# A Perceiver block on one core: identity products during the first load, high parts first, a value tile between the x transposes and the query products, and the first quad's keys split by chunks

## The edit

- TensorE makes ten products of the identity with itself before the first key product; their result is overwritten.
- The high part of the first context chunk is cast on GpSimd, that of Wk stays on ScalarE. For each slice the four high x high products come first, then the four with Wk's low part, then the four with the context's low part; in the last slice they go tile by tile.
- Wv is split in four slices, high on ScalarE and low on VectorE, and the first value tile waits slice by slice.
- x is loaded before Wq. The rows of x are transposed after the third value tile of the first chunk, and the fourth value tile stands between them and the query products. Wq's parts and the split of the second chunk are moved to other places in the order of ScalarE and VectorE.
- The value tile that was projected whole in front of the first quad becomes four filler steps; the fillers now go over eleven slots.
- The first 1536 keys of a batch's first quad are split before the last chunk's keys are ready, the last 512 after them.
- The sums of the ternary weights go to a free half bank instead of one of the ring.

```diff
@@ -53,7 +53,9 @@
 SLOTS_OF_QUAD = QUAD * HALVES
 TURN_LATER = 2
 WEIGH_LATER = 2
-FILLERS = (2, 1, 2, 1, 2, 1, 2, 1, 2, 2)
+FILLERS = (2, 2, 2, 2, 2, 2, 2, 2, 2, 1, 1)
+WARMING = 10
+EARLY_KEYS = KEYS - CHUNK
 SUMS_AT = 5
 
 
@@ -260,9 +262,11 @@
         attended_in = events("attended_in", ["wo", "before", "all"], 16)
         ternary_in = events("ternary_in", ["recurrence"], 16)
 
-        parts_split = events("parts_split", ["wv", *(("x", t) for t in range(B)), "wq", "q"])
-        slice_high, slice_low = (events(name, [*((k, part) for k in range(DT) for part in ("wk", "ctx")), "wq"])
-                                 for name in ("slice_high", "slice_low"))
+        parts_split = events("parts_split", ["wq", *(("x", t) for t in range(B)), "q"])
+        slice_high = events("slice_high", [*((k, part) for part in ("wk", "wv") for k in range(DT)), "wq"])
+        first_ctx_high = events("first_ctx_high", range(DT))
+        slice_low = events("slice_low", [*((k, part) for k in range(DT) for part in ("wk", "ctx")),
+                                         *((k, "wv") for k in range(DT))])
         ctx_split = events("ctx_split", range(1, B * CHUNKS))
         key_order = [(b, c, m) for b in range(B) for c in range(CHUNKS) for m in range(DT)]
         value_order = [(b, kt) for b in range(B) for kt in range(KTILES)]
@@ -303,7 +307,7 @@
 
 
         scores, work = Ring((0, 1, 2)), Ring((3, 4, 5, 6))
-        quad_out = psum[:, 7, 0:P]
+        quad_out, mean_out = psum[:, 7, 0:P], psum[:, 7, P:2 * P]
 
         def pair_bank(p):
             return 3 + 2 * (p % 2)
@@ -360,7 +364,7 @@
 
         def fillers(b):
 
-            tiles = [("values", VTILES * (CHUNKS - 1) + t) for t in range(1, VTILES)] + [("keys", DT - 1)]
+            tiles = [("values", VTILES * (CHUNKS - 1) + t) for t in range(VTILES)] + [("keys", DT - 1)]
             steps, at = [(tile, k) for tile in tiles for k in range(DT)], 0
             for count in FILLERS:
                 yield steps[at:at + count]
@@ -392,12 +396,12 @@
                 half, t = kt // VTILES % 2, kt % VTILES
                 if ks[0] == 0:
                     w, free = work.take(("values", b, kt), values_copied(b, kt))
-                    if b == 0 and kt == 0:
-                        pe.wait_ge(*parts_split.at("wv"))
                     if free:
                         pe.wait_ge(*free)
                 w = work.of["values", b, kt]
                 for k in ks:
+                    if b == 0 and kt == 0:
+                        pe.wait_ge(*slice_low.at(k, "wv"))
                     ch, cl = ctx_part[:, half, 0, k, t * P:(t + 1) * P], ctx_part[:, half, 1, k, t * P:(t + 1) * P]
                     pe.matmul(psum[:, w, :], ch, wv_hi[:, k, :], start=(k == 0), stop=False)
                     pe.matmul(psum[:, w, :], ch, wv_lo[:, k, :], start=False, stop=False)
@@ -408,22 +412,20 @@
             def join_sums(b):
                 window = WINDOWS[b]
                 columns = len(window.sums)
-                w, free = work.take(("mean", b), mean_ready.at(b))
                 pe.wait_ge(*weights_summed.at(b))
-                pe.wait_ge(*free)
-                pe.matmul(psum[:, w, 0:columns], ones[:, :], wsum[:, 0:columns], start=True,
+                pe.matmul(mean_out[:, 0:columns], ones[:, :], wsum[:, 0:columns], start=True,
                           stop=True).then_inc(*sums_joined.made(b))
 
-            def project_queries():
+            def turn_x():
                 for t in range(B):
                     w, free = work.take(("x", t), parts_split.at("x", t))
-                    if t == 0:
-                        pe.wait_ge(*constants.at("ident"))
                     pe.wait_ge(*row_normed.at(0, t))
                     pe.wait_ge(*free)
                     for k in range(DT):
                         mm = pe.transpose(psum[:, w, k * P:(k + 1) * P], x_in[:, t, k * P:(k + 1) * P], ident[:, :])
                     mm.then_inc(*x_turned.made(t))
+
+            def project_queries():
                 banks = []
                 for g in range(DT):
                     w, free = work.take(("q", g), q_scaled.at(g))
@@ -524,17 +526,32 @@
                 add_attention(b, b)
 
             def project_first_keys():
+                pe.wait_ge(*constants.at("ident"))
+                for _ in range(WARMING):
+                    pe.matmul(psum[:, 0, 0:P], ident[:, :], ident[:, :], start=True, stop=True)
                 banks = [work.take(("keys", 0, 0, m), keys_copied.at(0, 0, m))[0] for m in range(DT)]
-                for k in range(DT):
+                high = lambda k, m: wk_hi[:, k, m * P:(m + 1) * P]
+                low = lambda k, m: wk_lo[:, k, m * P:(m + 1) * P]
+                for k in range(DT - 1):
+                    ch, cl = ctx_part[:, 0, 0, k, :], ctx_part[:, 0, 1, k, :]
+                    pe.wait_ge(*slice_high.at(k, "wk"))
+                    pe.wait_ge(*first_ctx_high.at(k))
+                    for m, w in enumerate(banks):
+                        pe.matmul(psum[:, w, :], high(k, m), ch, start=(k == 0), stop=False)
+                    pe.wait_ge(*slice_low.at(k, "wk"))
+                    for m, w in enumerate(banks):
+                        pe.matmul(psum[:, w, :], low(k, m), ch, start=False, stop=False)
                     pe.wait_ge(*slice_low.at(k, "ctx"))
-                    ch, cl = ctx_part[:, 0, 0, k, :], ctx_part[:, 0, 1, k, :]
                     for m, w in enumerate(banks):
-                        wh, wl = wk_hi[:, k, m * P:(m + 1) * P], wk_lo[:, k, m * P:(m + 1) * P]
-                        pe.matmul(psum[:, w, :], wh, ch, start=(k == 0), stop=False)
-                        pe.matmul(psum[:, w, :], wh, cl, start=False, stop=False)
-                        mm = pe.matmul(psum[:, w, :], wl, ch, start=False, stop=(k == DT - 1))
-                        if k == DT - 1:
-                            mm.then_inc(*keys_projected.made(0, 0, m))
+                        pe.matmul(psum[:, w, :], high(k, m), cl, start=False, stop=False)
+                k = DT - 1
+                ch, cl = ctx_part[:, 0, 0, k, :], ctx_part[:, 0, 1, k, :]
+                pe.wait_ge(*slice_low.at(k, "ctx"))
+                for m, w in enumerate(banks):
+                    pe.matmul(psum[:, w, :], high(k, m), ch, start=False, stop=False)
+                    pe.matmul(psum[:, w, :], low(k, m), ch, start=False, stop=False)
+                    pe.matmul(psum[:, w, :], high(k, m), cl, start=False, stop=True).then_inc(
+                        *keys_projected.made(0, 0, m))
 
             project_first_keys()
             for b in range(B):
@@ -545,9 +562,10 @@
                         project_key_tile(b, c, i)
                     if b and tile == WINDOWS[b].mean_at:
                         join_sums(b)
+                    if b == 0 and (kind, c, i) == ("values", 0, VTILES - 2):
+                        turn_x()
                     if b == 0 and (kind, c, i) == ("values", 0, VTILES - 1):
                         project_queries()
-                project_value_tile(b, VTILES * (CHUNKS - 1))
                 beside = fillers(b)
                 for n in range(DT * b, DT * (b + 1)):
                     for i in range(SLOTS_OF_QUAD):
@@ -595,21 +613,26 @@
                 split(ctx_part[:, half, 0, :, :], ctx_part[:, half, 1, :, :],
                       ctx_raw[:, :, :]).then_inc(*ctx_split.made(number))
 
-            def split_first_keys(b):
-                n = DT * b
-                dve.wait_ge(*values_projected.at(b, VTILES * (CHUNKS - 1) - 1))
+            def split_early_keys(b):
+                n, those = DT * b, slice(0, EARLY_KEYS)
                 dve.wait_ge(*ctx_split.at(CHUNKS * b + CHUNKS - 1))
-                dve.wait_ge(*keys_copied.at(b, CHUNKS - 1, 0))
+                dve.wait_ge(*keys_copied.at(b, CHUNKS - 2, 0))
                 if b == 0:
                     dve.wait_ge(*queries_stored.at(QUAD - 1, QUAD - 1))
-                for j in range(QUAD):
-                    if b and j == 1:
-                        dve.wait_ge(*ternary_stored.at(b, 1))
+                split(stack_place(n, 0)[:, those], LOW_PLACES[0][:, those], kT[:, 0, those])
+
+            def split_first_keys(b):
+                n, those = DT * b, slice(EARLY_KEYS, KEYS)
+                dve.wait_ge(*keys_copied.at(b, CHUNKS - 1, 0))
+                dve.tensor_copy(stack_place(n, 0)[:, those], kT[:, 0, those]).then_inc(*keys_high_v.made(n, 0))
+                dve.wait_ge(*keys_high_v.at(n, 0))
+                dve.tensor_tensor(LOW_PLACES[0][:, those], kT[:, 0, those], stack_place(n, 0)[:, those].bitcast(F32),
+                                  ALU.subtract).then_inc(*keys_low_v.made(n))
+                if b:
+                    dve.wait_ge(*ternary_stored.at(b, 1))
+                dve.wait_ge(*values_projected.at(b, VTILES * (CHUNKS - 1) - 1))
+                for j in range(1, QUAD):
```

(56 more changed lines are left out.)

## The program it belongs to

```python
def reference(x, ctx_1024, fside, Wq, Wk, Wv, Wo, ...):
    # x (4,128,512), ctx_1024 (4,2048,512), fside (1,1,128,2048), Wq Wk Wv Wo (512,512), all fp32
    x = x + cross_attention(layernorm(x), ctx_1024, fside, Wq, Wk, Wv, Wo)
    x = x + hgrn_block_with_ternary_weights(layernorm(x), ...)
    x = x + mixture_of_experts(layernorm(x), ...)      # 8 experts, top 2
    return x

def cross_attention(xq, memory, bias, Wq, Wk, Wv, Wo):       # 16 heads of 32
    q = split_heads(xq @ Wq) * 32 ** (-0.5)
    k = split_heads(memory @ Wk)
    v = split_heads(memory @ Wv)
    weights = softmax(q @ k.T + bias, axis=-1)
    return join_heads(weights @ v) @ Wo
```

## The kernel as it stood

| what | value |
|---|---|
| time, median of 3 executions | 1025.89 us (1025.48 to 1026.36) |
| profiled execution, span from first to last instruction | 1023.7 us |
| TensorE matmul busy | 984.9 us (96%) |
| TensorE weight load busy | 808.5 us (79%) |
| VectorE busy | 611.0 us (60%) |
| ScalarE busy | 490.6 us (48%) |
| GpSimd busy | 260.7 us (25%) |
| mean granted TensorE clock | 0.995 of full speed |
| chain that ended last, by engine | PE 85%, POOL 5%, DVE 3%, DMA 3%, issue 3%, ACT 1% |

### Its profile

One profiled execution on the slowest core, in us unless ns is written; L12 is line 12 of the kernel. 1 busy time (PEld: TensorE's weight loads), 2 busy tenths in 40 slices (PEclk: granted clock), 3 DMA queues, 4 the chain that ended last, 5 costly groups with the idle time before them and its releaser, 6 DMA issues.

```text
span 1023.7 us, 18213 instructions
## 1 busy us (share of the span) xinstructions
PE 984.9 (96%) x7322; PEld 808.5 (79%) x7330; DVE 611.0 (60%) x1183; ACT 490.6 (48%) x633; POOL 260.7 (25%) x254
## 2 busy tenths in 40 slices
PE   7999999999999999999999999977999999999996
PEld 5887777887777888777888777553589999999995
DVE  5616985465986376987363986588852112455552
ACT  3211886162786146687151588568721102355552
POOL 1201830001840000750000770488501101111100
PEclk9999999999999999999999999999999999999998
DMA  8192861522871613880521886400069959599930
GB/s 287 52 192 66 191 163 56 200 83 78 191 189 46 272 42 128 190 209 10 196 70 39 185 178 223 189 6 1 21 212 378 378 181 338 201 378 353 339 115 14
DMA packets 77596, 169.92 MB, mean 166 GB/s; under 512 B 6472, under 2 KB 17608, under 8 KB 72384
## 3 DMA queue, kind: packets, MB, share of 16 engines
q1 hardware_dynamic: 75392, 163.87, 52.4%
q0 software_dynamic: 2112, 4.80, 2.1%
HBM read 119.01 MB, written 16.10 MB: 132 GB/s over the span
## 4 chain that ended last, share of the span: by engine, by line
PE 85%; POOL 5%; DVE 3%; DMA 3%; issue 3%; ACT 1%; SPq 0%; POOLq 0%; DVEq 0%; ACTq 0%
PE psum L477 11%; PE psum L2274 9%; PE psum L457 7%; PE psum L492 7%; PE psum L2289 6%; PE psum L402 6%; PE psum L403 6%; PE psum L404 6%; PE psum L385 5%; PE psum L386 5%; PE psum L387 5%; DMA xg<-xm_rows,row_id 2%; PE psum L2306 2%; PE psum L2308 2%; PE psum L2307 2%
## 5 line engine op out<-in xcount | busy, mean ns | idle before, releaser
L917 POOL CAST stack<-kT 128x2048 fp32r<-128x2048 f32 x32 | 63.9, 2002 | 404.4 <-DVE keys_lo L611 392.9
L658 DVE CUSTOM_DVE_ANT_0 prob<-psum,biasmap,top 128x512 f32<-128x512 f32 x192 | 144.2, 751 | 21.2 <-PE psum L457 11.5
L826 ACT ACTIVATE prob<-prob,top 128x2048 f32<-128x2048 f32 x64 | 128.6, 2009 | 26.6 <-DVE top L658 26.3
L477 PE MATMUL psum<-ident,prob 128*128 128x128 f32 x1024 | 134.9, 275 | 1.2 <-issue 0.8
L2274 PE MATMUL psum<-xT,wring 128*128 128x128 f32 (+3 forms) x1024 | 134.0, 291 | 0.4 <-ACT xT L2628 0.4
L477 PEld LDWEIGHTS psum<-ident,prob 128*128 128x128 f32 x1024 | 116.2, 141 | 22.4 <-issue 7.7
L2274 PEld LDWEIGHTS psum<-xT,wring 128*128 128x128 f32 x1024 | 130.4, 191 | 1.8 <-ACT xT L2628 0.7
L788 ACT COPY kT<-psum 128x512 f32<-128x512 f32 x64 | 37.2, 586 | 191.5 <-PE psum L387 191.5
L834 ACT COPY probT<-psum 128x1024 f32<-128x1024 f32 x96 | 96.5, 1010 | 46.9 <-PE psum L492 45.2
L402 PE MATMUL psum<-wv_hi,ctx_part 128*128 128x512 f32 x256 | 100.0, 390 | 0.0
L403 PE MATMUL psum<-wv_lo,ctx_part 128*128 128x512 f32 x256 | 99.8, 390 | 0.0
(11 more groups left out here) (271 smaller groups left out, 1740.0 us busy)
## 6 DMA issues: line engine op xcount, KB each, us to landing
wring<-in_w SPq DMA_DIRECT2D x64, 1024.0 KB, 9.0
ctx_raw<-in_ctx_t SPq DMA_DIRECT2D x15, 1024.0 KB, 5.5
stack<-stack SPq DMA_DIRECT2D x32, 256.0 KB, 4.7
early_stack<-early_stack SPq DMA_DIRECT2D x28, 256.0 KB, 5.2
prob<-in_w_gate_t SPq DMA_DIRECT2D x1, 5632.0 KB, 17.2
stack<-key_stack SPq DMA_DIRECT2D x20, 256.0 KB, 4.2
query_stacks<-prob SPq DMA_DIRECT2D x16, 256.0 KB, 5.4
qstack<-query_stacks SPq DMA_DIRECT2D x16, 256.0 KB, 5.4
```

The lines of the kernel that those rows point to most:

```text
L477: mm = pe.transpose(psum[:, w + i, j * P:(j + 1) * P], prob[:, prob_slot(n, j), kt * P:(kt + 1) * P], ident[:, :])
L658: dve.tensor_tensor_reduce(prob[:, slot, keys], psum[:, scores.of[n, j, c], :], biasmap[:, keys], 1.0, top[:, h, (c + 1) % 2:(c + 1) % 2 + ...
L826: act.activation(prob[:, slot, :], prob[:, slot, :], ACT.Exp, bias=top[:, h, 1:2], scale=-1.0, accum_out=top[:, h, 2:3]).then_inc(*raised. ...
```

## Timing with the edit

New time over old: 0.9965, so close to no change.

| | before | after |
|---|---|---|
| median, 10 executions each | 1026.18 us (1025.48 to 1030.39) | 1023.01 us (1021.73 to 1025.58) |
| ratio, 95% interval | 1 | 0.9965 [0.9953, 0.9977] |
| span of the profiled execution | 1023.7 us | 1021.4 us |

By the ratio the kernel became 3.6 us faster (2.4 to 4.8); the two medians lie 3.2 us apart. The time of 1023.0 us lies in the predicted range; the forecast was 1021.8 us.

What follows compares the result with a forecast made beforehand. Up to the fourth batch the TensorE stream was taken to limit the kernel. Opening 2.8 us and first quads 1.2 us: 1025.9 - 2.8 - 1.2 = 1021.9 us, stated as 1021.8, range 1019.3 to 1023.9.

Steps and rivals of the forecast that it cites:

- The slow start: Opening: identity products, begun at about 1.6 us, take over TensorE's slow phase, 7.5 x 0.18 = 1.4 us gained.
- High parts first: Opening: high parts split on two engines let the first product start near 5.6 us, 1.35 us more gained.
- The 0.35 us charged for a late copy of the first key tile: Opening: ScalarE, splitting Wv, copies the first key tile late; 0.35 us taken back from the keys' 2.75 us.
- The value tile behind the transposes: Opening, queries: this tile covers the 0.88 us wait for the low part of the rows.
- a charge of 0.5 us for value tile 2: Opening: VectorE does its work in order and so copies value tile 2 late, a loss of 0.5 us.
- the opening gave: Opening in sum: 2.75 - 0.35 + 0.88 - 0.5 = 2.8 us gained.
- The first quads: First quad of each of four batches: 0.3 us net gained a batch, 1.2 us in all.
- The wait for the stack of key parts: Ahead of the first score: the 0.78 us wait stays or grows by 0.2 us.
- The wait at the second pair of transposes: First quads: with two filler steps a slot, the 0.44 us wait for probT should shrink.
- strongest way to the other side: Late copies and transfers for heads 1 to 3: TensorE waits 1.3 us more per first quad, 1029 us; chance of slower 0.03.
- the early split: First quads: splitting three quarters of the keys early shortens the chain before the stack's transfer by about 2.6 us.

## Review

### Why the prediction was right, and where it was wrong

**Main cause.** The kernel became 3.6 us faster (ratio 0.9965, 2.4 to 4.8 us) because TensorE's stream of useful products starts earlier and at full rate. With the opening part of the change alone the kernel took 1022.37 us against 1026.94 on the same chip (ratio 0.9947, interval 0.993 to 0.9964); with the part that acts on the first quads alone it took 1027.04 us (ratio 1.0004, interval 0.9989 to 1.0018). The whole gain is the opening's. By the traces the first quads gave 2.1 us of it back; the times, by which the first-quad part alone lies between 1.1 us faster and 1.8 us slower, neither show nor exclude most of that.

**The slow start: right in kind, its size varies.** The prediction gave the identity products (throwaway products on a constant, made while the first load is on its way) 1.4 us, for a slow phase in which products start 0.43 us apart instead of 0.25. The 0.25 was read as 3.00 us for 12 products, which counts the long end of the last one; from start to start it is 0.227 us, and the eight slow products of that trace make 1.6 us. In that trace the slow phase took about 3.3 us; in a second trace of the same kernel it took about 6 us, and the second chunk's keys started 1.01 us later. Without the identity products the changed kernel brought its first value product at 19.28 instead of 16.66 us, 2.6 us later. By the times they are worth 1.4 us over two chips (ratios 0.9979 and 0.9965), or 1.6 us on one chip: the changed kernel without them took 1025.26 us, with them and fillers in ten slots 1020.92, and of these 4.34 us the shorter batches are 2.79. They also ran on a little too long: the first slice was ready at 5.21 us and the first key product started at 5.68, 0.47 us later, where without identity products it started 0.14 us after the cast; so they cost about 0.3 us, by estimate from these rows. The Trainium skill's page "TensorE: Matmul & The Clock Gate", in its section on the HAM clock gate, says that an idle array stands at 1.2 GHz and goes to 2.4 GHz once it has been kept busy. The spacing in the traces agrees, 0.427 us and 0.227 us for 512 columns, though the granted clock in the profile's rows reads 1.00 over the whole opening.

**High parts first: right.** Expected was a first product near 5.6 us and, together with the identity products, keys done 2.75 us earlier. The first key product started at 5.68 us instead of 6.98, 1.3 us earlier, and the first value product, which ends the keys, at 16.66 instead of 19.58 us, 2.9 us earlier. The 0.35 us charged for a late copy of the first key tile was not paid: that copy started at 15.46 us, and the value product followed the last key product without a gap. All of the opening's changes but the identity products together are worth 1.8 us by the medians on one chip: 1025.26 us with them against 1027.04 without, the first-quad part in both.

**The value tile behind the transposes: right.** It was to cover the 0.88 us wait for the rows' low part, at a charge of 0.5 us for value tile 2, copied late. From the first value product to the first query product the changed kernel took 13.04 us instead of 13.67: 0.6 us gained, 0.4 expected. In sum the opening gave 3.7 us between the two traces, 4.7 us against the second trace of before, where 2.8 was expected.

**The first quads: wrong, and this is the step that failed.** The prediction wanted 0.3 us less in each batch, 1.2 in sum. Measured from the start of the second chunk's keys to the last product with the values, the four batches took 620.2 instead of 618.1 us, 2.1 us more: about 0.2, 0.3, 1.4 and 0.3 us in batches 0 to 3.
- The wait for the stack of key parts ahead of the first score was said to stay or grow by 0.2 us. It grew from 0.78 to 0.93 us in batch 0 and from 0.55 to 0.61 to about 0.8 in the others. This part was right.
- The wait at the second pair of transposes, 0.44 us for probT in batch 0 and 0.27 in the others, was said to shrink. A longer one, for ScalarE's copy of the last key tile, took its place: 0.96 us in batch 0 and about 0.95 us in the others. The prediction counted TensorE's work per slot and did not follow ScalarE's order: with the filler steps spread over eleven slots the tile ends just when ScalarE starts a 2.0 us exponential, and the transposes need the bank that the copy frees. With the same steps put into ten slots the tile was copied ahead of the exponential, the wait fell to 0.43 us, and the four batches took 617.4 us, 2.8 us less than in the changed kernel. Then batches 0, 1 and 3 took 0.3 to 0.4 us less than before, which is what the prediction wanted.
- Two thirds of the loss fall in batch 2. There VectorE, earlier than before, waits 1.34 us for the store of the ternary weights, and its passes over the scores start late. This alone doesn't lengthen the batch: with the fourth value tile projected ahead of the quad again, VectorE waited 1.35 us and batch 2 took 155.55 us, no longer than batch 1. It costs where the moved tile covers it no more. The prediction's strongest way to the other side, 1.3 us more in each first quad by late copies and transfers for heads 1 to 3, came about in this one batch.

**What the early split was worth.** The prediction had it right that splitting three quarters of the keys early brings the stack sooner and that the moved value tile takes the cover away. It did not ask what the split is worth with the tile left in place. With that tile ahead of the quad again, and the fillers in their old order, the waits of 0.8 to 0.9 us for the stack were gone in all four batches, and the four batches took 614.7 us: 3.4 us less than before and 5.5 less than in the changed kernel, of which 2.8 are the filler order and 2.7 the tile. The kernel took 1017.38 us against 1027.59 on the same chip (ratio 0.9906, interval 0.9883 to 0.9928). So the first quads had a gain to give; moving the value tile and the slot in which the key tile ended spent it.

**Why the total still fell near the forecast.** That is luck: two errors cancel. The opening gave 0.9 to 1.9 us more than the 2.8 expected, and the first quads cost 2.1 us where they were to give 1.2. By the traces the changed kernel ends its attention 1.6 us before the first trace of before (660.8 against 662.3 us) and 2.5 us before the second (663.3). The measured 3.6 us is larger than both. How long the slow phase of the kernel before lasts in its executions without a trace isn't known, so the share of the remainder that it explains stays open. So does the rest of the execution behind the attention, which the change doesn't touch: it took 361.4 and 361.0 us in the two traces of before and 360.6 in the changed kernel, and in all eight traces 359.5 to 363.2 us, longest where the granted clock fell between 700 and 740 us.

### What to carry to other kernels

If the matrix engine's first products run at a lower rate, let it do throwaway products on a constant while the first load is on its way, and trace more than one execution before you size that, as the length of the slow phase varies. Stop them before the first operands are ready, or they hold up the work that they were to speed up. When a chain is made shorter (here by splitting operands as they come), don't in the same step remove the work that covered it: the two cancel, and each should be tried alone. And before filler work is moved by a slot, look at what the engine that drains its bank does in that slot: here a copy of 0.6 us stood behind a 2.0 us activation, and TensorE waited 0.5 to 0.7 us longer in every batch.

### What the runs showed of the hardware

- The slow first phase of TensorE is not of one length. After standing idle since the start TensorE was slow for about 3.3 us from its first product in one trace of the kernel before and about 6 us in another, about 3.6 us with the first-quad part alone, 5.8 us in the changed kernel without identity products and about 3.6 us with them. The profile's granted clock reads 1.00 in all of them; only the spacing shows it, 0.427 us for 512 columns (1.2 columns in a nanosecond) and then 0.227 us (2.26).
- Two casts of 128x512 on GpSimd in the changed kernel: the first, beside an idle VectorE, took 0.61 us; the second overlapped two subtractions there and took 1.03 us, and the later subtraction took 0.95 instead of 0.69 us:

```profile
7.24 0.61 POOL L932 CAST ctx_part<-ctx_raw 128x512 fp32r<-128x512 f32 x1 [2.03 <-DMA ctx_raw<-in_ctx_t]
...
8.47 0.68 DVE L762 TENSOR_TENSOR ctx_part<-ctx_raw,ctx_part 128x512 fp32r<-128x512 f32 x1
...
8.60 1.03 POOL L932 CAST ctx_part<-ctx_raw 128x512 fp32r<-128x512 f32 x1 [0.74 <-DMA ctx_raw<-in_ctx_t]
9.23 0.95 DVE L759 TENSOR_TENSOR wk_lo<-prob,wk_hi 128x512 fp32r<-128x512 f32 x1
```

  The Trainium skill's page "SBUF — State Buffer", in its section "SBUF: two separate sides", says that VectorE and GpSimd share one pair of ports as an exclusive lock, which an operation of VectorE with two SBUF inputs takes against one of GpSimd that reads SBUF. These rows agree in kind: both engines were slower where they overlapped. It cost TensorE nothing here, since the slice was not needed yet: all key products follow each other without a wait.
